# Selected attention with experts: order of the last down product and of the second kept round, and the experts' z on two engines

## The edit

In every turn TensorE makes the last down product of `older` after the context products and the query of `soon`, not ahead of them, and ScalarE takes its result out of PSUM at the matching place. The second round of kept scores of `now` is issued at chunk 9 ahead of that chunk's transposes, not at the end of chunk 10, and ScalarE's second exponential moves with it. The first tile of the experts' z is computed on VectorE for all eight batches; before, that was so for the last two alone, and GpSimd did both tiles of the other six. GpSimd computes its tile of z ahead of the residual add of `older`.

```diff
@@ L0_selected_tensor
-        if older:
-            expert_down_tensor(k, pe, s, older, PAIRS_E - 1)
         if soon:
             context_kv_tensor(k, pe, s, soon, HI + 1)
             after(pe, s, soon, "zT")
             query_tensor(k, s, soon, s.zT, HI)
+        if older:
+            expert_down_tensor(k, pe, s, older, PAIRS_E - 1)
+        if soon:
             after(pe, s, soon, "k")
...
+            if now and j == 9:
+                kept_scores_tensor(k, pe, s, now, 1)
             if last and j >= 3:
                 expert_turn_tensor(k, pe, s, last, j - 3)
...
-            if now and j == 10:
-                kept_scores_tensor(k, pe, s, now, 1)
@@ L0_selected_scalar
             expert_aT_scalar(k, act, s, older, PAIRS_E - 1)
-            experts(act, s, older, "out_ps")
-            if older.n:
-                act.wait_ge(*s.sig.at("done", 0, older.n - 1, 1))
-            a(flat(s.f.out), k.ps[:, 3, :], ACT.Copy).then_inc(*s.sig.up("f_out"))
         if now:
             drop_scalar(k, act, s, now, 0)
         if soon:
             context_kv_scalar(k, act, s, soon, HI + 1, True)
             context_kv_scalar(k, act, s, soon, HI + 1, False)
             query_scalar(k, act, s, soon, HI)
+        if older:
+            experts(act, s, older, "out_ps")
+            if older.n:
+                act.wait_ge(*s.sig.at("done", 0, older.n - 1, 1))
+            a(flat(s.f.out), k.ps[:, 3, :], ACT.Copy).then_inc(*s.sig.up("f_out"))
...
+            if now and j in (7, 9):
+                turned_probs_scalar(k, act, s, now, j // 9)
             if last and j >= 3 and j % 2:
                 expert_aT_scalar(k, act, s, last, (j - 3) // 2)
-            if now and j == 7:
-                turned_probs_scalar(k, act, s, now, 0)
-        if now:
-            turned_probs_scalar(k, act, s, now, 1)
@@ between_vector
             expert_norm_vector(k, dve, s, last, i)
-        if last.n in SHARED_Z:
-            expert_half_z_vector(k, dve, s, last)
+        expert_half_z_vector(k, dve, s, last)
@@ expert_z_gpsimd
-    for t in ((1,) if u.n in SHARED_Z else (0, 1)):
-        k.nc.gpsimd.tensor_scalar(s.f.z[:, t, :], k.xs[:, SPARE + 2 * u.n + t, :], s.f.mv[:, t, 0:1],
-                                  s.f.rstd[:, t:t + 1], ALU.subtract, ALU.mult).then_inc(*s.sig.up("f_z"))
+    k.nc.gpsimd.tensor_scalar(s.f.z[:, 1, :], k.xs[:, SPARE + 2 * u.n + 1, :], s.f.mv[:, 1, 0:1], s.f.rstd[:, 1:2],
+                              ALU.subtract, ALU.mult).then_inc(*s.sig.up("f_z"))
@@ L0_selected_gpsimd
+        if last:
+            expert_z_gpsimd(k, pool, s, last)
         if older:
             x = x_at(k, older.n)
             experts(pool, s, older, "out")
             k.nc.gpsimd.tensor_tensor(x, x, s.f.out, ALU.add).then_inc(*s.sig.up("done"))
-        if last:
-            expert_z_gpsimd(k, pool, s, last)
```

More of the change, by code:

```diff
@@ L1780, in expert_gates_vector @@
         v.scalar_tensor_tensor(f.gate, f.kept, 0.5, over(f.rec), ALU.mult, ALU.mult).then_inc(*s.sig.up("f_gate"))
-SHARED_Z = (B - 2, B - 1)
 def expert_half_z_vector(k, dve, s, u):
```

## What the kernel has to compute

```python
x = x + _L0_xattn_ref(_layernorm(x), ctx_1024, ...)   # 16 heads of 16; of the 77 scores of a query the 32 largest are kept, then softmax
x = x + _L0_ffn_ref(_layernorm(x), ...)               # router over 8 experts, the best 2 kept, and 2 shared experts;
                                                      # each: (silu(z @ w1) * (z @ w3)) @ w2, weighted by its gate
```

## Where the time went without the edit

| | before |
|---|---|
| median of 3 runs | 3287.49 us |
| span of the profiled execution | 3285.4 us |
| TensorE busy | 2996.5 us (91%) |
| VectorE busy | 1884.9 us (57%) |
| ScalarE busy | 1236.1 us (38%) |
| GpSimd busy | 453.8 us (14%) |

### One profiled run, no edit

How to read it: one execution, slowest core, us unless ns; L and a number is a source line. 1 busy time by engine, 2 the same in 40 slices (tenths; PEclk the granted TensorE clock), 3 DMA queues, 4 the chain that set the end, 5 groups by cost and what they waited for, 6 DMA issues and landing times.

```text
span 3285.4 us, 52265 instructions
## 1 busy us (share of the span) xinstructions
PE 2996.5 (91%) x20671; PEld 1989.7 (61%) x20671; DVE 1884.9 (57%) x6444; ACT 1236.1 (38%) x1935; POOL 453.8 (14%) x470
## 2 busy tenths in 40 slices
PE   7999999988998888888888799997999999998988
PEld 4766657855554555555555456565666677765653
DVE  5444343799989256665676867674244444334455
ACT  2212222345555432223333458643333333223443
POOL 0010101123433300000010236510000000000000
PEclk9999999989998999989999769998999999998999
DMA  3000000010000100000000011000000000000000
GB/s 124 1 1 1 1 1 1 1 51 1 1 1 1 56 8 1 1 5 1 1 1 1 18 34 27 19 31 26 0 1 0 1 1 1 1 1 1 9 1 26
DMA packets 22029, 37.76 MB, mean 11 GB/s; under 512 B 2132, under 2 KB 19733, under 8 KB 20760
## 3 DMA queue, kind: packets, MB, share of 16 engines
q1 hardware_dynamic: 20968, 34.02, 3.0%
q10 hardware_dynamic: 816, 0.39, 0.0%
HBM read 26.81 MB, written 2.10 MB: 9 GB/s over the span
## 4 chain that ended last, share of the span: by engine, by line
PE 74%; DVE 18%; ACT 5%; issue 2%; DMA 0%; DVEq 0%; SPq 0%; POOL 0%; ACTq 0%; POOLq 0%
PE ps L414 43%; DVE arena L567 4%; PE ps L613 3%; ACT arena L648 2%; PE ps L2996 2%; PE ps L515 2%; PE ps L2304 2%; PE ps L3015 2%; PE ps L2258 2%; PE ps L1534 2%; PE ps L701 2%; PE ps L660 2%; DVE arena L1872 1%; PE ps L552 1%; PE ps L2869 1%
## 5 line engine op out<-in xcount | busy, mean ns | idle before, releaser
L414 PE MATMUL ps<-weights,arena 128*128 128x256 f32 (+4 forms) x2480 | 701.1, 432 | 21.0 <-ACT arena L1681 5.6
L414 PEld LDWEIGHTS ps<-weights,arena 128*128 128x128 f32 (+1 forms) x2480 | 466.7, 199 | 188.1 <-issue 92.9
L414 PE MATMUL ps<-arena,weights 128*128 128x256 f32 (+4 forms) x1726 | 563.4, 475 | 14.7 <-DMA weights<-in_w_L_attn 6.0
L414 PEld LDWEIGHTS ps<-arena,weights 128*128 128x128 f32 (+1 forms) x1726 | 319.8, 193 | 220.5 <-issue 155.3
L414 PE MATMUL ps<-arena 128*128 128x256 f32 (+4 forms) x1618 | 428.1, 418 | 6.0 <-ACT arena L4531 1.5
L414 PEld LDWEIGHTS ps<-arena 128*128 128x128 f32 (+2 forms) x1618 | 298.8, 188 | 116.6 <-issue 76.0
L648 ACT ACTIVATE arena<-ps 77x2048 f32<-77x2048 f32 (+1 forms) x112 | 209.9, 1875 | 171.7 <-PE ps L613 156.9
L567 DVE TENSOR_REDUCE arena<-ps 128x16 f32<-128x1232 f32 (+2 forms) x96 | 179.0, 1865 | 153.7 <-PE ps L552 50.4
L829 POOL TENSOR_TENSOR x<-x,weights 128x512 f32<-128x512 f32 x32 | 43.8, 1369 | 1244.0 <-DVE arena L795 1196.4
L1872 DVE MATCH_REPLACE8 arena<-arena 128x77 f32<-128x77 f32 x1024 | 214.5, 226 | 0.0
L2271 ACT ACTIVATE arena<-ps 128x1536 f32<-128x1536 f32 x128 | 185.7, 1452 | 73.3 <-PE ps L2260 66.9
(11 more groups left out here) (410 smaller groups left out, 4517.5 us busy)
## 6 DMA issues: line engine op xcount, KB each, us to landing
arena<-arena SPq DMA_DIRECT2D x156, 32.0 KB
weights<-in_w_L_ffn SPq DMA_DIRECT2D x1, 3848.0 KB, 11.5
weights<-in_w_L_attn SPq DMA_DIRECT2D x1, 3840.0 KB, 15.3
weights<-in_w_L_xattn SPq DMA_DIRECT2D x3, 1024.0 KB, 6.4
weights<-in_w_L_ffn SPq DMA_DIRECT2D x1, 3072.0 KB, 9.9
x<-in_x SPq DMA_DIRECT2D x2, 1024.0 KB
weights<-in_w_L_xattn SPq DMA_DIRECT2D x1, 2048.0 KB, 7.4
out<-x SPq DMA_DIRECT2D x8, 256.0 KB, 2.2
```

What stands on the lines that cost most here:

```text
L414: ins = k.nc.tensor.matmul(out, lhsT, rhs, start=start and i == 0, stop=i == n - 1)
```

## A guess before measuring

The prediction took a loop between TensorE and VectorE, through z and the attention output, as the bound. Gains of 5 (z), 5 (kept round) and 1 (down product) less 1 (added tiles) gave 10 us, or 3277 us, 8 times in 10 between 3266 and 3289.

## Measured

Change in run time: -0.23%.

The changed kernel took 3284.87 us (median of 20 runs, 3275.28 to 3291.66), the kernel before 3290.97 us on the same chips (median of 20, 3282.52 to 3298.95). The ratio is 0.9977, with a 95% interval of 0.9968 to 0.9985: 0.23% faster, 7.6 us.

What follows compares the result with a forecast made beforehand.

Steps and rivals of the forecast that it cites:

- TensorE and VectorE form a loop, and a turn of it sets the time: In the changed stage: neither engine bounds alone; VectorE waits for transposed attention output (14.2 us), TensorE for z (10.4 us).
- z comes 1.22 us earlier in six batches, 5 us of gain: Experts' z split over GpSimd and VectorE: up to 7.3 us, less what TensorE did not wait for; counted 5 us.
- The row of 10.4 us: Profile row of TensorE's waits for z, 10.4 us in 7 turns, released by VectorE's residual add and norm.
- Six tiles of 0.414 us on VectorE, of which 1 us shows: Added z tiles on VectorE: 2.5 us more work on an engine that was waiting; about 1 us counted as loss.
- The second kept round: the 7.0 us of waits go nearly all, 5 us: Kept scores a chunk earlier: attention products find their probabilities, so 7.0 us in 7 waits nearly vanish; counted 5 us.
- The last down product: its 4.9 us of waits, in a shadow, 1 us: Down product behind the query: waits for transposed activations filled with other products, in the shadow of z's norm; counted 1 us.
- The way to the other side: Rival: VectorE already paces the turn; added tile and waiting scalar engine lengthen each turn 0.8 us, ending at about 3293 us.
- The ceiling of 2.4 us a turn: Most a turn could gain: VectorE's own waits, 2.8 us a turn, less the added 0.414; 14 us in six turns.

## Afterwards

### Why the time moved as it did, and where the prediction was right and wrong

The measured gain of 7.6 us (ratio 0.9977) is two gains less a loss. The main cause of the gain is the second kept round at chunk 9: alone it took the kernel to 0.9957 of its time, 14 us, and TensorE's wait for its exponential, 7.0 us in seven turns of 55 us, went away. On top of the late down product and add it gave 10 us (0.9948 for 0.9979). The last down product behind the query, with the residual add on GpSimd thereby late, gave 7 us alone (0.9979); on top of the kept round the two kernels with and without it had 0.9948 and 0.9957, with intervals that overlap. Halving z over two engines lost 12 us alone (1.0037), and about 9.5 us on top of the other two: with z put back as it was, the changed kernel took 0.9948 of the time of before.

Point by point:

- *TensorE and VectorE form a loop, and a turn of it sets the time.* Right. A turn is the time from one residual add of the attention on VectorE to the next. Moving VectorE's gate steps (the work on the router's logits) 12 places earlier in the changed kernel cut the mean turn from 54.27 to 52.36 us, and VectorE then had turns without a wait for TensorE. But the loop was closed at the wrong place. The prediction ran it through z; it runs through the router's logits, which VectorE takes up at a fixed place of its order.
- *z comes 1.22 us earlier in six batches, 5 us of gain.* This is the step that failed, in sign. z did come earlier: GpSimd took 1.33 us for its one tile, 2.43 us for two before. With z put back in the changed kernel TensorE waited 14.1 us for z and 8.9 us for the logits; with z halved it waited 7.7 us for z and 22.5 us for the logits (2.2 us in the kernel before). The time saved at z was spent again at the logits. The row of 10.4 us was also read too widely: 5.0 us of it is one wait, in a batch whose z was halved before too.
- *Six tiles of 0.414 us on VectorE, of which 1 us shows.* Too small. Each tile lies on the loop whole: VectorE's way from the attention output to the logits was 18.52 us without and 18.97 us with it, 0.45 us a turn, 2.7 us in six batches.
- *Left out of the sum: TensorE's clock.* With z halved and nothing else, TensorE had three stretches near a granted clock of 0.5 in each of the five middle turns, one of them over the transposes that VectorE waits for. The tile explains 0.41 of the 2.89 us that a turn lost; 0.94 us came by the late output product and 1.54 us in TensorE's part. With the kept round early, no turn had the stretch over the transposes, and z cost 0.8 to 1.0 us a turn. The whole time does not show that saving: z cost 15 us on top of the kept round and 9.5 us on top of both other pieces, for 12 us alone.
- *The second kept round: the 7.0 us of waits go nearly all, 5 us.* The mechanism is right (0.2 us of those waits are left), the size is not: 11.4 us in the stage, 14 us in the whole. The wait was 1.0 us a turn on the loop, and the middle turns fell by that (55.14 to 54.09 us). The slow turn of 56.82 us went as well, and the last turn fell from 57.08 to 53.61 us with the granted clock at 0.94 for 0.85. That fewer holes in TensorE's work kept the clock up there is argued from what stands side by side in the traces.
- *The last down product: its 4.9 us of waits, in a shadow, 1 us.* The row was read wrongly. Those 4.9 us are the router's product waiting for ScalarE's copy of the turned z; they stayed (5.5 us after). The 7 us of this piece alone came from elsewhere: GpSimd's residual add (1.09 us) no longer ran beside the norm, where it stretched one VectorE instruction from 0.16 to 1.08 us in every turn that had an add. VectorE's way to the logits fell by 0.95 us (19.45 to 18.50).
- *The way to the other side* (VectorE paces, the added tile and waits make a turn 0.8 us longer) has the size of what z did with the other two pieces in place, 0.83 us a turn: 0.45 us by the tile and 0.38 us in TensorE's part. But VectorE did not pace the turn, it still waited 1.7 to 2.6 us a turn for TensorE, and the second kept round, which this rival counted as a cost, was the largest gain.

So the total of 3277 us was near and its range held, but by errors that cancelled, which is luck: 5 + 5 + 1 - 1 = 10 us of gain was forecast, and the pieces measured alone are about -12, +14 and +7. Of the 7.9 us by which the time came out above the forecast, 3.5 us are the base, 3290.97 us for the 3287.49 us that the forecast started from. The ceiling of 2.4 us a turn did not hold either: with the gate steps moved, turns of 51.8 us were reached, 3.3 us below 55.14, with 0.95 us of it taken off VectorE's own way by the late add.

Open is how much of z's cost in the whole lies in this stage. With the kept round, z added 5.3 us between the first and the last add, and 15 us by the ratios; with all three, 5.2 and 9.5 us. The rest would lie outside these turns, where next to nothing of the change stands. In the eight traces that part lasted from 2894.9 to 2910.3 us, so one execution each cannot show it. The instruction of VectorE that started at 550.5 or 550.6 us in the three kernels with the kept round late, ahead of the stage, started at 553.5 to 555.8 us in the five with it early; the cause of that is not known. Why TensorE's slow stretch over the transposes comes in turns 2 to 6 in one kernel (z halved alone) and in one of these turns in another (the kernel before) is not settled either: both have the same 1.0 us wait ahead of the transposes. What the traces show is a count: the transposes were slow (1.37 to 1.97 us for 1.09) in 9 of 21 turns with the kept round late and in none of 35 with it early, though in two of the five early kernels they were slow once ahead of the first turn.

### What to carry to other kernels

When an engine works through a fixed order with other work inserted at chosen places, find the next thing that its consumer takes from it before you speed up an input: an earlier z is worth nothing when the logits keep their place. A removed wait ahead of a dependent step can come with more than its length: here 1.0 us a turn went, and seven turns became 11.4 us shorter, with TensorE's clock higher in the slowest of them. A long add on GpSimd should fall where VectorE runs instructions of one tensor input, as the MAX8 and MATCH_REPLACE8 of the selection here.

### What the runs showed of the hardware that was not expected

- A VectorE scalar_tensor_tensor on 128x2 with two SBUF inputs took 1.08 to 1.09 us in place of 0.16 us, once per turn, in each of the seven turns of all four kernels in which GpSimd did its residual add ahead of z, while that tensor_tensor of 1.09 us ran. In the other four kernels MAX8 and MATCH_REPLACE8 beside the same add took 0.22 to 0.24 us, as elsewhere.
- TensorE's granted clock fell to 0.5 (1.2 GHz) in the third turn of the kernel before, although it was busy for 50.6 of that turn's 55.13 us; it had been busy for 2.2 of the 4 us from 819.3 to 823.3. With z halved alone it fell over eight transposes too, which took 1.83 us for 1.09.
- GpSimd needs 1.22 us for the z tile of 128x256 that VectorE does in 0.41 us, and 1.33 us when it starts beside VectorE's.
